# A graph layer's chunk ends, reordered on VectorE, TensorE and ScalarE

**Profile.** One profiled execution on the slowest core, in us unless ns is written; L12 is line 12 of the kernel. 1 busy time (PEld: TensorE's weight loads), 2 busy tenths in 40 slices (PEclk: granted clock), 3 DMA queues, 4 the chain that ended last, 5 costly groups with the idle time before them and its releaser, 6 DMA issues. The chain is left out here.

```text
span 1476.3 us, 19262 instructions
## 1 busy us (share of the span) xinstructions
PE 1043.7 (71%) x4222; PEld 730.5 (49%) x4222; DVE 1028.9 (70%) x2506; ACT 594.3 (40%) x2272; POOL 852.3 (58%) x882
## 2 busy tenths in 40 slices
PE   1989688888888888988986001657667565756658
PEld 1434466666666666666663001435435343444436
DVE  3534778898998898899886985646555564656454
ACT  1112167888887887787886352000000000000002
POOL 0000577777776777677651042777777777777760
PEclk9999879999999999999999555878777886888788
DMA  5111566666666666666652003333333333333332
GB/s 158 43 43 71 159 198 199 186 193 194 188 196 182 187 193 195 175 191 196 186 171 91 0 0 118 106 104 107 104 105 105 105 106 105 106 104 107 104 89 87
DMA packets 76626, 194.10 MB, mean 131 GB/s; under 512 B 15722, under 2 KB 31462, under 8 KB 76518
## 3 DMA queue, kind: packets, MB, share of 16 engines
q0 software_dynamic: 55168, 169.92, 39.9%
q1 hardware_dynamic: 19602, 22.32, 4.5%
q10 hardware_dynamic: 1748, 0.64, 0.2%
HBM read 179.79 MB, written 13.03 MB: 131 GB/s over the span
## 5 line engine op out<-in xcount | busy, mean ns | idle before, releaser
L592 POOL DMA_INDIRECT ring<-qv_tab,v_src x440 | 434.0, 986 | 329.5 <-POOLq L204 154.5
L1174 PE MATMUL bank<-h_ring,hot 128*128 x880 | 288.2, 472 | 283.6 <-issue 211.1
L1124 POOL DMA_INDIRECT h_ring<-h_tab,e_idx x416 | 394.6, 949 | 154.2 <-issue 91.1
L649 ACT ACTIVATE ring<-ring 128x64 f32<-128x64 f32 x1760 | 437.4, 334 | 0.0
L1174 PEld LDWEIGHTS bank<-h_ring,hot 128*128 128x128 f32 x880 | 188.6, 233 | 371.0 <-issue 344.4
L1199 DVE TENSOR_TENSOR acc_odd<-acc_odd,bank 128x256 f32 x440 | 185.1, 421 | 227.0 <-PE bank L1174 222.6
L688 PE MATMUL bank<-kx,hotT 128*128 x880 | 243.4, 402 | 70.9 <-ACT hotT L610 67.8
L697 PE MATMUL bank<-ring,hot 128*128 128x261 f32 x880 | 258.6, 396 | 5.1 <-ACT ring L649 3.7
L688 PEld LDWEIGHTS bank<-kx,hotT 128*128 128x128 f32 x880 | 165.7, 197 | 127.6 <-issue 106.5
L863 DVE TENSOR_TENSOR acc<-acc,bank 128x261 f32 x440 | 184.8, 420 | 43.0 <-PE bank L697 31.1
L1140 ACT COPY ownT<-bank 128x256 f32<-128x256 f32 x25 | 9.3, 372 | 493.3 <-PE bank L1148 493.3
(11 more groups left out here) (222 smaller groups left out, 789.9 us busy)
## 6 DMA issues: line engine op xcount, KB each, us to landing
ring<-qv_tab,v_src POOLq DMA_INDIRECT x440, 3.7
h_ring<-h_tab,e_idx POOLq DMA_INDIRECT x416, 2.7
qv_tab<-qv_out SPq DMA_DIRECT2D x25, 256.0 KB, 2.0
h_tab<-xs SPq DMA_DIRECT2D x5, 640.0 KB, 3.4
out_dram<-kx SPq DMA_DIRECT2D x24, 128.0 KB
xs<-in_x_dram SPq DMA_DIRECT2D x4, 640.0 KB, 8.1
kx<-in_x_dram SPq DMA_DIRECT2D x4, 640.0 KB
xs<-in_x_dram SPq DMA_DIRECT2D x1, 512.0 KB
```

Source lines behind the costliest of these rows:

```text
L592: pool.indirect_dma_start(one_step(r, 0, 2 * D), None, qv_tab, bass.IndirectOffsetOnAxis(ap=v_src[:, r:r + 1], axis=0)).then_inc(got[r % R ...
L649: A.activation(part, part, ACT.Copy, scale=one_step(r, EX + h, EX + h + 1)).then_inc(scaled, 1)
L1124: pool.indirect_dma_start(h_ring[:, e % RH, :], None, h_tab, bass.IndirectOffsetOnAxis(ap=e_idx[:, e:e + 1], axis=0)).then_inc(h_got[e % R ...
L1174: T_.matmul(bank[r % 4][:, 0:D], hot[:, r % HR, :], h_ring[:, bass.ds(places[r % LOADED], 1), :], start=True, stop=True).then_inc(sums_don ...
```

**Timings so far.**

- time, median of 3 runs: 1482.24 us (1479.57 to 1485.32)
- the profiled execution: 1478.09 us, its span 1476.3 us
- granted TensorE clock, whole span: 0.869
- VectorE product of a pair of steps (L789): 679 ns, x220
- VectorE row sums of a group (L796): 1209 ns, x110
- VectorE one-hot build of a group (L780): 687 ns, x110
- VectorE sum of a step (L863): 420 ns, x440
- ScalarE scaling of one head of a step (L649): 334 ns, x1760
- first scaling-down of `acc` (L852), first and last of 21: starts 231.5 us and 784.5 us

**Task.**

```python
q, k, v = ((feat @ W.T + b).reshape(n, H, D) for W, b in ...)      # H = 4 heads of D = 64
e = einsum('ehd,ehd->eh', q[src], k[dst]) * scale
m = segment_max(e, dst)
ex = exp(e - m[dst])
denom = segment_sum(ex, dst)
agg = segment_sum((ex / denom[dst])[:, :, None] * v[src], dst)
...
# second layer: segment sum of h[src] * edge_weight, mean by degree, then a linear layer
```

**Change tried.** In the last group of a chunk VectorE does both products and the row sums first, and then the sums, the mask, the build and both column scans between each other. `scan_back` so falls in that group and no longer in the next. In the first group of the next chunk the row scan follows the first product, and the three maxima and the shift stand ahead of the build and the row sums. On TensorE `turn_rows` and `carry_back` move one place ahead, `turn_scores` stands ahead of the last sum, and `spread_fade` is issued one group sooner, ahead of that group's last sum. ScalarE scales one step instead of two ahead of the copy of the one-hot matrix in the groups that begin with exponentials. No arithmetic is added or left out.

```diff
--- before.py
+++ after.py
@@ -656,10 +656,13 @@
                         if v % PER == 0:
                             exponentials(v // PER)
                         scale_v(v, 0)
-                        scale_v(v, 1)
+                        if v % PER > 0:
+                            scale_v(v, 1)
                     if g + 1 < GR:
                         copy_hot(g + 1)
                     if v >= 0:
+                        if v % PER == 0:
+                            scale_v(v, 1)
                         scale_v(v, 2)
                         scale_v(v, 3)
                     if g % PER == 1 and g < GR:
@@ -743,31 +746,34 @@
                     spread_k(0, m, tiles)
                 for g in range(GR + LAG):
                     v = g - LAG
+                    chunk_ends = g % PER == PER - 1 and g < GR
+                    chunk_begins = g % PER == 0 and 0 < g <= GR
                     if v >= 0:
-                        if v % PER == 0 and v > 0:
-                            spread_fade(v // PER)
                         sum_v(v, 0)
+                    if chunk_begins:
+                        turn_rows(g // PER - 1)
+                    if v >= 0:
                         sum_v(v, 1)
                     if g + 1 < GR:
                         turn_hot(g + 1)
-                    if g > 0 and g % PER == 0 and g <= GR:
-                        turn_rows(g // PER - 1)
+                    if chunk_begins:
+                        carry_back(g // PER - 1)
                     if v >= 0:
                         sum_v(v, 2)
                     if g + 1 < GR:
                         if (g + 1) % PER == 0:
                             tiles = load_node_tiles(pe, (g + 1) // PER)
                         spread_k(g + 1, 0, tiles)
-                    if g > 0 and g % PER == 0 and g <= GR:
-                        carry_back(g // PER - 1)
+                    if chunk_ends:
+                        turn_scores(g // PER)
+                    if v + 1 > 0 and (v + 1) % PER == 0 and v + 1 < GR:
+                        spread_fade((v + 1) // PER)
                     if v >= 0:
                         sum_v(v, 3)
                     if g + 1 < GR:
                         spread_k(g + 1, 1, tiles)
                     if g % PER == 2 and g < GR:
                         turn_cuts(g // PER)
-                    if g % PER == PER - 1 and g < GR:
-                        turn_scores(g // PER)
 
             @block.vector
             def _(dve):
@@ -880,48 +886,61 @@
                 tiles = coming = load_node_tiles(dve, 0)
                 for g in range(GR + LAG):
                     v = g - LAG
-                    chunk = g // PER - 1
-                    new_chunk = g > 0 and g % PER == 0 and g <= GR
+                    chunk_ends = g % PER == PER - 1 and g < GR
+                    chunk_begins = g % PER == 0 and 0 < g <= GR
                     if v == 0:
                         dve.wait_ge(acc_zeroed, 1)
                     if v > 0 and v % PER == 0:
                         tiles = coming
                         fade_open(v // PER, tiles[0])
+                    if chunk_ends:
+                        multiply(g, 0)
+                        multiply(g, 1)
+                        reduce(g)
+                        if v >= 0:
+                            add_sum(v, 0, tiles)
+                        mask(g // PER)
+                        if v >= 0:
+                            add_sum(v, 1, tiles)
+                        if g + 2 < GR:
+                            build(g + 2)
+                        scan_on(g // PER)
+                        if v >= 0:
+                            add_sum(v, 2, tiles)
+                        scan_back(g // PER)
+                        if v >= 0:
+                            add_sum(v, 3, tiles)
+                        continue
                     if g < GR:
                         multiply(g, 0)
-                    if new_chunk:
-                        scan_back(chunk)
+                    if chunk_begins:
+                        scan_rows(g // PER - 1)
                     if v >= 0:
                         add_sum(v, 0, tiles)
                     if g < GR:
                         multiply(g, 1)
-                    if new_chunk:
-                        scan_rows(chunk)
+                    if chunk_begins:
+                        top_of_from(g // PER - 1)
                     if v >= 0:
                         add_sum(v, 1, tiles)
+                    if chunk_begins:
+                        top_of_both(g // PER - 1)
+                        if v >= 0:
+                            add_sum(v, 2, tiles)
+                        top_of_to(g // PER - 1)
+                        shift_scores(g // PER - 1)
                     if g + 2 < GR:
                         build(g + 2)
                     if g < GR:
                         reduce(g)
                     if v >= 0 and v % PER == PER - 1 and v + 1 < GR:
                         coming = load_node_tiles(dve, (v + 1) // PER)
-                    if new_chunk:
-                        top_of_from(chunk)
+                    if chunk_begins and g >= 2 * PER:
+                        open_top(g // PER - 1)
                     if v >= 0:
-                        add_sum(v, 2, tiles)
-                    if new_chunk:
-                        top_of_both(chunk)
-                    if g % PER == PER - 1 and g < GR:
-                        mask(g // PER)
-                    if v >= 0:
+                        if not chunk_begins:
+                            add_sum(v, 2, tiles)
                         add_sum(v, 3, tiles)
-                    if new_chunk:
-                        top_of_to(chunk)
-                        shift_scores(chunk)
-                        if chunk >= 1:
-                            open_top(chunk)
-                    if g % PER == PER - 1 and g < GR:
-                        scan_on(g // PER)
 
         stage.close()
 
```

**Effect.** Change in run time: -1.3%.

The kernel after takes 1463.13 us (median of 7 runs, 1462.13 to 1464.34) against 1483.26 us before (median of 8 runs, 1477.37 to 1486.19). The ratio is 0.9871, with a 95% interval of 0.9853 to 0.989: 20 us faster. The profiled pair differs by 15.9 us (spans 1476.3 and 1460.4 us); its run of before, at 1478.09 us, was faster than seven of the eight.

A forecast was written before the change was run, and what follows sets the result against it. The prediction took VectorE to bound the kernel where the change acts: 44 us of waits saved, 11 us lost to the back carry, 33 us net, giving 1449 us, 8 in 10 between 1432 and 1471 us.

The forecast's parts named there:

- the back carry: VectorE's wait at a chunk's turn for TensorE's back-carry matmuls: 20 to 24 us in place of 11.1, 11 lost.
- the sooner shift and the sooner copy: At a chunk's turn VectorE shifts scores before build and row sums, ScalarE copies about 1 us sooner; together 44 us saved.
- both waits have one origin: VectorE's waits for sums (24.8 us) and factor (23.1 us) stem from late shifted scores delaying ScalarE's copy; 42 to 46 back.
- the factor sooner in TensorE's queue: Scaling-down factor issued a group's sum sooner on TensorE, so VectorE's wait of 23.1 us should go nearly whole.
- The way to the other side that was named: TensorE, held in the last group for the mask, delays sums and scans: 3 us a chunk, 1493 us; slower 0.03.

**Why the prediction was right, and where its terms were not.**

The forecast was 1449 us with a range of 1432 to 1471 us, faster with a chance of 0.90. The kernel went from 1483.26 to 1463.13 us: the direction and the range held, the gain was 20 us and not 33. In part that was luck: some 6 us of it came from a granted clock that no longer fell, which the prediction did not have, while the back carry and waits for VectorE's own results cost more than it allowed.

The kernels side by side, by chunks of the first layer (from one scaling-down of `acc` to the next, first 19, profiled runs):

| kernel | 19 chunks, us | at clock 1.00: chunks, median us | below: chunks, us |
|---|---|---|---|
| before | 528.96 | 15, 27.53 | 4, 28.80 to 29.52 |
| after | 517.05 | 19, 27.18 | 0 |
| before, with ScalarE's split alone | 504.88 | 19, 26.50 | 0 |
| after, without the split | 572.69 | 1, 27.72 | 18, 28.11 to 30.68 |
| before, with the factor's matmuls sooner | 549.87 | 8, 27.44 | 11, 28.14 to 31.08 |
| after, with the factor's matmuls put back | 517.15 | 19, 27.19 | 0 |
| after, with the build moved into the wait | 505.42 | 19, 26.55 | 0 |
| after, with the fall of the maximum computed first | 514.22 | 19, 27.02 | 0 |

**The main cause.** ScalarE's copy of the one-hot matrix stands one step's scaling (about 0.95 us) sooner at each turn of a chunk. With that move alone in the kernel before, the time falls to 1451.1 us (ratio 0.9813, 0.9789 to 0.9837), although the shifted scores come no sooner. With it alone taken out of the kernel after, the time rises to 1524.41 us beside a kernel before of 1479.39 (ratio 1.0325). The rise is mostly one of the clock: behind nearly every pause for the late copy the granted clock fell to about half, and such a chunk took 30.7 us, where one at full clock took 27.72. At the same clock the split is worth 1.0 us a chunk in the kernel before and 0.5 us in the kernel after. The chain is ScalarE's copy, TensorE's spread of k, the sum that TensorE issues behind it, and VectorE's add of that sum. Everything else in the change costs some 12 us net once the split is there: 20 chunks take 541.2 us in the kernel after and 529.4 us with the split alone.

**Wrong: what the reordering of VectorE and TensorE gives.** The prediction counted the sooner shift and the sooner copy as one saving. With the split alone VectorE's waits for sums and factor in 20 chunks are already down from 44.2 to 13.5 us. The rest of the change takes them to 3.5, 10.0 less, and pays for it with 15.0 us more for the back carry (9.7 to 24.7), 2.7 more for VectorE's own results (13.8 to 16.5) and 3.1 of busy time (487.17 to 490.24): 10.8 us lost net, for a stretch that is 11.8 us longer. Without the split it gains nothing either, even at full clock: 27.72 us a chunk against 27.53 before.

**Right: both waits have one origin.** The prediction put VectorE's waits for sums and for the scaling-down factor down to ScalarE's late copy and expected 42 to 46 of 47.9 us back. In 20 chunks they fell from 44.2 to 3.5 us, 40.7 back. Over the stretch from 180 to 790 us, from which the forecast was made, they fell from 47.9 to 11.9 us, 36.0 back; of the 11.9, 6.5 stand behind the last scaling-down.

**Wrong: the factor sooner in TensorE's queue.** The prediction said that the factor's wait goes because it is issued sooner. Put back to its old place in the kernel after, the wait stays away and the time is 1466.41 us (ratio 0.989, not to be told from the 0.9871 of the kernel after). Moved alone in the kernel before, the same late copy now holds factor and sum together: the factor's wait of 23.1 us goes but for 4.2, VectorE's wait for the sum grows from 21.1 to 55.0 us, and a chunk at full clock takes as long as before (27.44 and 27.53 us). That this kernel is slower all the same, 1501.08 us (ratio 1.012), lies in the clock, which was lower in 11 of its first 19 chunks and in four before. Why it fell there more often is not shown.

**Mis-sized: the back carry.** The forecast was 20 to 24 us in place of 11.1 us; it was 28.2 us in the same stretch. The estimate let TensorE begin at the end of the row scan or just behind it. But the row scan is now so early that TensorE is still turning the next one-hot matrix, which stands ahead of these matmuls: at one turn the scan ended at 409.21 us, they began at 409.54, took 1.77 us, and VectorE, with 0.92 us of work to put in between, waited 1.18 us. (The 2.45 us that the prediction gave the old order for this also held 0.30 us of waiting.) That this is on the path is shown: with the one-hot build of 0.60 us moved into that wait, it fell from 24.7 to 12.2 us in 20 chunks and the time to 1452.86 us (ratio 0.9793).

**Missing: waits for its own result.** Where VectorE adds two sums to `acc` with nothing between, or scales `acc` down right behind a sum, it waits 0.21 us. They rose from 7.6 to 16.5 us in 20 chunks. Before, VectorE waited for TensorE at many of these places, 29 times at a sum and 20 times at the factor; after, 7 times and never. Two sums in a row start 0.63 us apart, a sum and an independent operation 0.34 us. The Trainium skill, page "VectorE: DVE Perf Modes", section "The DRAIN you can't avoid", reports a chain of copies in which a semaphore after each cost nothing extra. Here each such wait shows 0.21 us of idle time and puts about 0.3 us more between the starts, and for this kernel the measurement decides. No run here takes the semaphore out of a pair that depends on each other, so it is not shown whether the semaphore or the dependence costs it.

**Missing: 2.8 us of busy time** in VectorE (487.46 to 490.24 us in 20 chunks).

With the terms as measured the account of 20 chunks is 40.7 - 16.0 - 8.9 - 2.8 = 13.0 us, for a stretch that is 11.8 us shorter. The rest up to the 15.9 us between the two profiled spans lies outside it, 1.9 us ahead and 2.2 us behind; the rest up to 20 us is the spread of the kernel before, whose profiled run was at its fast end. Of the runs of this kernel whose clock is on record, the slowest had the lowest over its whole span and the fastest the highest (1489.94 us at 0.856, 1473.9 us at 0.870), so the clock may account for that rest too; this is not shown.

**Next to no cost: ScalarE's new wait for the fall of the maximum**, 26.8 us, which the prediction had not seen either. With the fall computed right behind the shift that wait goes, and the time stays at 1462.06 us (ratio 0.9857, a chunk 27.02 us against 27.18): ScalarE was ahead by nearly that much, and waited for TensorE instead.

**The way to the other side that was named did not come.** It was that TensorE, held for the mask in the last group of a chunk, delays sums and scans, at 3 us a chunk and 1493 us; these do not go together, since 3 us in 22 chunks on top of 1449 us would be 1515 us. TensorE is held for the mask (13.8 us of waits of its weight loads after), but VectorE shows no wait for the turned scores. The way that did exist was not foreseen, and the split closed it: with the rest of the change but without the split, TensorE's pause for the copy of about 1.5 us is followed by 7.4 us at a granted clock of 0.54, and the kernel takes 1524.41 us.

**What to carry to other kernels.**

When three engines are each busy for 83 to 88% of a stage, look for the small hand-over that one of them owes the others and move it ahead of its bulk work: here one copy ahead of four scalings gave more than the reordering of the two busiest engines. Follow a wait back to its origin before its last link is moved: the factor's matmuls moved ahead without that won nothing at full clock, and the clock fell more often. When two kernels are compared by stages, compare pieces at the same granted clock first: half of the gain in the profiled chunks (5.8 of 11.9 us), and most of the 45 us lost without the split, were the clock. Before a round trip to another engine is started sooner, count what work remains to fill it: a build of 0.60 us, put back into it, was worth 10 us.

**What the runs showed of the hardware that was not expected.**

TensorE's clock fell inside a stage in which TensorE was busy for nine tenths of the time. Its granted clock was 1.00 up to a pause of 1.47 us for the copy (1.89 us in the kernel before with only the factor's matmuls moved) and 0.53 to 0.54 for the 7 us behind it, which is near the lower of its levels, 1.2 of 2.4 GHz; a spread of k that took 1.03 us took 1.91 us. The Trainium skill, page "TensorE: Matmul & The Clock Gate", section "Part 1: The HAM clock gate (the "warmup" mystery)", describes a gate that passes either half or all of the pulses, depending on how busy TensorE has been; the rows agree with two levels.

The length of the pause alone does not decide it. The kernel before paused 1.88 or 1.89 us for that copy at 19 of the first 20 turns (2.24 us at one), and its clock was lower in four of the first 19 chunks; with the factor's matmuls moved alone the pauses were the same and it was lower in 11. The kernel after without the split paused less, 1.46 or 1.47 us, and its clock was lower in 18 of 19. With pauses for the copy of at most 0.8 us (after) and of 0.93 or 0.94 us, once 1.29 (split alone), no chunk of the first 19 was below 1.00. A fall cost about 2.9 us: 30.7 us a chunk against 27.72 in the kernel without the split, 30.4 against 27.44 in the one with the factor moved. What else decides between the two outcomes was not tried and stays open.
